# One tensor for all small on-chip tensors, and no warming activation, in an attention and feed-forward kernel

### What is the reference?

```python
# x: 4096 x 256, 16 heads of 16, float32
qkv = x @ W_attn + b_attn
att = softmax(q @ k.T / sqrt(16) + alibi + causal)      # per head
x = layernorm(x + (att @ v) @ W_proj + b_proj)
h = silu(lin(x, w1) ) * lin(x, w2)                      # 256 -> 1024
h = gelu(lin(h, h1)); h = gelu(lin(h, h2))              # 1024 -> 1024, exact gelu
out = layernorm(x + lin(h, w3))                         # 1024 -> 256
# lin(x, w, s) = (x @ w.T) * s
```

### Which lines change?

All the small tensors (statistics, moments, the inverse deviations, the bits of the branch on the weights) become slices of one tensor of 384 bytes per partition, with slots at multiples of 32 bytes. The tensors asked for behind them then begin at a multiple of 128 bytes. The one-column Silu activation ahead of the feed-forward loop, and the tensor that it wrote, are gone. The arithmetic is the same.

```diff
+SMALL = 384
@@ ffn
         x1T_hi = sb("x1T_hi", [P, KC, TB], F32R)
         x1T_lo = sb("x1T_lo", [P, KC, TB], F32R)
-        warm = sb("warm", [P, 1], F32)
         gate = sb("gate", [P, 2, TB], F32)
@@ ffn, scalar
             split_x1T(0)
-            nc.scalar.activation(warm[:], minus_half[:, 0:1], ACT.Silu)
             with act.Fori(0, NT - 1) as i:
                 layers(i, False)
@@ build
         shared.y_ready = sem("y_ready")
-        shared.low_bits = sb("low_bits", [P, 1], I32)
-        shared.low_bits_f = sb("low_bits_f", [P, 1], F32)
         shared.low_step = sem("low_step")
         shared.w3_loaded = sem("w3_loaded")
         shared.Ks = sb("Ks", [P, 2, NT, 2, TB], F32R)
...
         shared.x = sb("x", [P, SUB, C], F32)
         shared.z = sb("z", [P, SUB, C], F32)
         shared.x1 = sb("x1", [P, SUB, C], F32)
-        shared.stats = sb("stats", [P, SUB, 6], F32)
-        shared.moments = sb("moments", [P, SUB, 2], F32)
-        shared.var_eps = sb("var_eps", [P, SUB], F32)
-        shared.rstd = sb("rstd", [P, SUB], F32)
-        shared.minus_half = sb("minus_half", [P, SUB], F32)
-        shared.ones = sb("ones", [P, 1], F32)
-        shared.low_sum = sb("low_sum", [1, 1], I32)
+        small = sb("small", [P, SMALL // 4], F32)
+        shared.stats = small[:, 0:6 * SUB].rearrange("p (s a) -> p s a", a=6)
+        shared.moments = small[:, 8 * SUB:10 * SUB].rearrange("p (s a) -> p s a", a=2)
+        shared.var_eps = small[:, 10 * SUB:11 * SUB]
+        shared.rstd = small[:, 12 * SUB:13 * SUB]
+        shared.minus_half = small[:, 14 * SUB:15 * SUB]
+        shared.low_bits = small[:, 16 * SUB:16 * SUB + 1].bitcast(I32)
+        shared.low_bits_f = small[:, 18 * SUB:18 * SUB + 1]
+        shared.ones = small[:, 20 * SUB:20 * SUB + 1]
+        shared.low_sum = small[0:1, 22 * SUB:22 * SUB + 1].bitcast(I32)
```

### Where does the old version spend its time?

The page is one execution under the profiler, slowest core; times in us unless marked ns, Lnnn a source line. Parts: engine busy times, 40 slices in busy tenths (PEclk is TensorE's granted clock), DMA queues, the critical chain, the costliest instruction groups (busy, mean ns, idle before and its releaser), DMA issues. The chain is left out here.

```text
span 2287.1 us, 38596 instructions
## 1 busy us (share of the span) xinstructions
PE 2243.7 (98%) x14818; PEld 1286.1 (56%) x14818; DVE 1713.1 (75%) x2851; ACT 1453.5 (64%) x2851; POOL 148.9 (7%) x254
## 2 busy tenths in 40 slices
PE   6999999999999999999999999999999999999998
PEld 3444444445444444444444444434888888888887
DVE  3878999998999998999999899973553643643642
ACT  3337887787777787878877787888443443443442
POOL 4440000000000000000000000000000000000000
PEclk9999999999999999999999999999999999999999
DMA  7753000017200011100012300013100100100000
GB/s 221 243 181 82 18 13 13 14 29 243 58 21 21 1 47 55 35 21 20 20 42 65 130 6 6 6 52 123 67 10 28 37 9 28 37 9 28 9 10 10
DMA packets 72873, 118.15 MB, mean 52 GB/s; under 512 B 11744, under 2 KB 37088, under 8 KB 72496
## 3 DMA queue, kind: packets, MB, share of 16 engines
q1 hardware_dynamic: 63232, 102.68, 14.4%
q10 hardware_dynamic: 7440, 12.85, 1.7%
q0 software_dynamic: 2048, 0.56, 0.1%
HBM read 79.84 MB, written 48.30 MB: 56 GB/s over the span
## 5 line engine op out<-in xcount | busy, mean ns | idle before, releaser
L636 DVE TENSOR_REDUCE x<-psum 128x1 f32<-128x512 f32 (+3 forms) x2176 | 1312.8, 666 | 161.9 <-PE psum L422 90.2
L602 ACT ACTIVATE probs<-psum 128x512 f32<-128x512 f32 (+3 forms) x2304 | 1115.6, 572 | 295.6 <-PE psum L445 186.5
L445 PE MATMUL psum<-Qs,Ks 54*128 54x512 f32 (+3 forms) x2304 | 834.1, 445 | 2.2 <-ACT w_early L566 1.4
L419 PE MATMUL psum<-Ks,Qs 52*128 52x512 f32 (+3 forms) x2304 | 763.2, 423 | 5.8 <-DVE x L636 3.1
L445 PEld LDWEIGHTS psum<-Qs,Ks 54*128 54x128 f32 x2304 | 381.0, 186 | 559.3 <-ACT probs L602 532.6
L467 PE MATMUL y_psum<-probs,Vs 128*32 128x512 f32 (+3 forms) x4608 | 576.8, 573 | 1.0 <-ACT acc L591 1.0
L419 PEld LDWEIGHTS psum<-Ks,Qs 52*128 52x128 f32 x2304 | 375.2, 186 | 73.2 <-DVE x L636 51.3
L979 PE MATMUL hid_psum<-hid_hi,Ks 128*128 128x512 f32 x1024 | 402.7, 393 | 0.0
L979 PE MATMUL hid_psum<-hid_lo,Ks 128*128 128x512 f32 x1024 | 400.9, 391 | 0.0
L1125 DVE TENSOR_TENSOR hid_lo<-full_f,hid_hi 128x512 fp32r<-128x512 f32 x192 | 135.9, 708 | 260.9 <-ACT hid_hi L1054 259.8
L1052 ACT ACTIVATE full_f<-hid_psum,scales 128x512 f32<-128x512 f32 x128 | 88.1, 688 | 303.1 <-PE hid_psum L979 303.0
(11 more groups left out here) (105 smaller groups left out, 1189.1 us busy)
## 6 DMA issues: line engine op xcount, KB each, us to landing
parts_dram<-w_early SPq DMA_DIRECT2D x32, 512.0 KB, 3.8
Ks<-parts_dram SPq DMA_DIRECT2D x192, 64.0 KB, 2.8
Qs<-parts_dram SPq DMA_DIRECT2D x144, 64.0 KB
yT_dram<-acc ACTq DMA_DIRECT2D x32, 256.0 KB, 2.6
Ks<-ffn_w_copy_dram SPq DMA_DIRECT2D x16, 512.0 KB, 11.3
Vs<-v_ones_dram SPq DMA_DIRECT2D x24, 256.0 KB, 2.9
yT<-yT_dram SPq DMA_DIRECT2D x32, 128.0 KB
sums<-yT_dram SPq DMA_DIRECT2D x32, 128.0 KB
```

Of the source, the lines that this page charges most:

```text
L419: mm = nc.tensor.matmul(psum[:, r % RINGS, at:at + w], Qs[rows, tb, slot, u * P:(u + 1) * P], Ks[rows, g % 2, c, slot, 0:w], start=True, s ...
L445: mm = nc.tensor.matmul(psum[:, bank[e], 0:TB - skip], Ks[rows, g % 2, s // SUB, slot, (s % SUB) * P:(s % SUB + 1) * P], Qs[rows, tb, slot ...
L602: nc.scalar.activation(probs[:, e % PSLOTS, 0:TB - skip], psum[:, bank[e], 0:TB - skip], ACT.Exp).then_inc(exp_done, 1)
L636: nc.vector.reduce_max(chunk_max[:, tb, half, slots[0]:slots[-1] + 1, u, c], psum[:, r % RINGS].rearrange("p (s k) -> p s k", s=len(slots) ...
```

### How fast was the old version?

| | |
|---|---|
| median time | 2290.54 us |
| the profiled execution's own time | 2288.85 us |
| its span in the profile | 2287.1 us |
| TensorE matmuls busy | 2243.7 us, 98% |
| TensorE weight loads busy (overlap the matmuls) | 1286.1 us, 56% |
| VectorE busy | 1713.1 us, 75% |
| ScalarE busy | 1453.5 us, 64% |
| GpSimd busy | 148.9 us, 7% |
| mean DMA rate | 52 GB/s |
| mean granted TensorE clock | 0.992 |

### What happened to the run time?

About level: a run takes 0.23% more time than it did.

The kernel after takes 2295.78 us (median of ten runs), the kernel before 2290.55 us (ten runs): a ratio of 1.0023, with a 95% interval of 1.0014 to 1.0031. It became slower by about 5 us; 12 us less were forecast, in a range that ended at 2294 us.

The account below looks back on a forecast made before the run. TensorE was taken to bound the kernel almost throughout. Placement gains of 3, 13 and 6.5 us, together about 22 us, were nearly halved to 12 us off 2290.5, giving 2279 us, range 2258 to 2294 us.

Parts of the forecast that it names:

- TensorE sets the pace throughout, the rest has slack: Attention and feed-forward: TensorE busy 547.25 of 550 us and 299.06 of 300 us; VectorE and ScalarE have slack there.
- The warming is worth 0 us: Ahead of the feed-forward loop: removing the Silu saves about 0 us; the first gate's 1.28 us load was there before.
- The small tensors are rounded to 32 bytes, x1T lies at 96, hid at 0 modulo 128 before: Addresses before: 32-byte rounding assumed, putting Ks at 64, Qs, Vs, probs and x1T at 96, hid at 0 modulo 128.
- x1T's matmuls gain 5.6 ns each, 3 us together: Feed-forward, first layer: 512 matmuls streaming x1T each get some 5.6 ns shorter if the moving operand's start matters, 3 us.
- The matmuls that stream Qs and probs gain too, 13 and 6.5 us: Attention: 2304 matmuls streaming Qs save 13 us, and 4608 streaming probs, in groups of four side by side, 6.5 us.
- The hid matmuls stay as they are, since hid does not move: Feed-forward, two 1024 x 1024 layers: the matmuls streaming hid have no term in the forecast gain of about 22 us.
- The way to the other side: Feed-forward: relation between tensors counts, 2048 hid matmuls fall to x1T's pace, 11 us, so 2302 us; chance of slower 0.13.

### Why was the prediction wrong?

The measured outcome has one main cause: the change moved Ks, which holds the weights of the two 1024 x 1024 layers, from 64 to 0 modulo 256 bytes, while their moving operand hid stayed at 128. That took the 2048 matmuls of L979 from one start every 229 ns to one every 232.6 ns, 2048 x 3.6 ns = 7.4 us. With Ks (and x, z, x1 behind it) put back by 64 bytes, the kernel took 2288.5 us instead of 2295.8. With these four moved by 128 bytes it took 2284.5 us, and with x, z and x1 alone moved by 128 it stayed near the kernel after (2294.4 us, and the distance between starts 232.4 ns).

L979 is the line of the two 1024 x 1024 layers, with weights in Ks and hid streamed. L964 is the line of the first layer, with weights in w_early and x1T streamed.

The mean distance between starts at full clock, without those over 300 ns (breaks), by where the two operands lie modulo 256:

| weights at | moving operand at | ns between starts | seen in |
|---|---|---|---|
| 128 | 128 | 227 | L964 after; L979 with Ks moved up by 128 bytes |
| 0 | 0 | 227 | L979 with x1T, hid and all else behind the small tensor moved up by 128 bytes |
| 64 | 128 | 229 | L979 before |
| 128 | 0 | 232 | L964 in that same kernel |
| 0 | 128 | 232.6 | L979 after (232.4 to 233.0 in the other kernels with these places) |
| 128 | 96 | 233 | L964 before |

Point by point:

- **TensorE sets the pace throughout, the rest has slack.** Right for the feed-forward stage: putting Ks back by 64 bytes took 7.3 us off the stretch of L979 and as much off the kernel. For attention it was not shown. VectorE is busy there for 643.65 of 700 us, and 532.6 us of the idle time ahead of the weight loads of one of the two score lines ended with an exponential of ScalarE; the 98% of busy matmuls is made of records that overlap.
- **The warming is worth 0 us.** Right: put back alone it gave 2295.2 us against 2295.8.
- **The small tensors are rounded to 32 bytes, x1T lies at 96, hid at 0 modulo 128 before.** Right, by the addresses of the program.
- **x1T's matmuls gain 5.6 ns each, 3 us together.** Right in size: they went from 233 to 227 ns, and moving x1T and its neighbours, with hid and Ks in place, was worth 2.0 to 2.8 us. The reason given, the start of the moving operand by itself, was wrong: with x1T at 0 modulo 256, a better multiple still, they went back to 232 ns, while their weights stayed at 128.
- **The matmuls that stream Qs and probs gain too, 13 and 6.5 us.** This step failed, and it held 19.5 of the 22.5 us that were added up and then nearly halved to 12. Between 227 and 1454 us of the trace attention became 0.3 us slower. Ks 128 bytes further on, which puts Ks and Qs at the same place modulo 256, left the same stretch at 1226.98 us, against 1227.02 before and 1227.29 after. Nor did it react to Ks as a moving operand: the 2304 matmuls that stream Ks under Qs had no term in the sum, and Ks moved from 64 to 0. What makes attention insensitive was not tried and stays open. It may be that a matmul gains nothing where TensorE waits for VectorE and ScalarE; also, the score matmuls use 52 to 54 rows of the array, run in pairs on two halves, and change places with the matmuls of other lines.
- **The hid matmuls stay as they are, since hid does not move.** Failed, and this is the step that turned the sign. The 233 against 229 ns of the two lines was put down to the moving operand, and the weights, in which the lines also differ, got a clause. The change moved the weights of 2048 matmuls and the moving operand of 512.
- **The way to the other side** named the right thing, the relation between tensors, with hid's matmuls at x1T's pace, 11 us; they lost 7.4 us of it. It was given a chance of 0.13.

The sum that should have been made: 2048 x 3.6 ns less 512 x 5.8 ns, 4.4 us slower; measured were 5.2 us, and 5.3 us in the stretch from the first start of L979 to the last, which holds seven eighths of x1T's gain.

The Trainium skill ("TensorE: Matmul & The Clock Gate", section "Step-by-step: what each phase is for") says that TensorE reads SBUF through two independent ports, one for the moving operand, one for the weight load. By that one would not expect the place of one operand to matter to the other. The traces here show that it does: the same 128x512 stream takes 227 or 232.6 ns as the other operand moves by 128 bytes. Another section of the page, "Wait — 56ns, not 53.3ns?", gives 215.7 ns for back-to-back matmuls of 512 columns at full clock; the float32r matmuls of the two lines here, with a weight load of 188 ns for each, have in no trace a mean distance under 226.8 ns.

### What carries over to other kernels?

Aligning every large tensor to 128 bytes is no gain in itself. In a stream of full-array matmuls of 512 columns that each load their weights, the pace went by the distance between the weights and the moving operand modulo 256 bytes; equal places were best, at 227 ns against 229 to 233. The matmuls of 256 columns and those of attention did not show it, so it is worth looking for only where such a stream sets the pace. So compare, in the trace of the kernel before, the start-to-start times of all lines of one shape, with the addresses of both operands beside them, and when a change shifts tensors, count the matmuls for each operand that moves. In this kernel moving Ks up by 128 bytes turned a loss of 5 us into a gain of 6 us (2284.5 us).

### What did the runs show of the hardware that was not expected?

- The place of the weights against the moving operand is worth up to 6 ns in each 128x512 float32r matmul with its own weight load: 227 ns where they are equal modulo 256 bytes, 232 to 232.6 ns where they differ by 128, 229 ns where they differ by 64. Where they differ by 32 it was 233 ns, so the cost does not follow the size of the difference. Other differences were not run, and why it is so stays open.
- Between matmuls of 256 columns in the same kernel, the mean distance stayed at 119.9 ns with the places 128 bytes apart, against 119.7 to 119.9 ns at equal places.
- Away from equal places, the distance is no constant: starts repeat 226, 229, 232 ns or alternate between 237 and 229 ns, and the pattern changed in the middle of a layer after a break in the stream. At equal places it is 226 or 227 ns nearly throughout: in 1935 of the 2026 distances within L979 with Ks moved up by 128 bytes.
- The time of the kernel before varies with the granted clock from 2284.5 us (0.994) to 2297.9 us (0.986), more than the change moves it.
